# Gating kernel on two images: where the running sum's zeros lie, when GpSimd's tables are made, and which rows VectorE takes first

## The chip, the cores and the metric

The kernel runs on the 8 cores of one Trainium2 chip. Each core takes 2 of the 16 images; no core waits for another. The time is the device time of the slowest core, in microseconds; lower is better.

## The reference, cut to what matters

```python
x = x + conv(gn(x))                       # x: (16, 224, 224, 64) f32
# gn: 32 groups of 2 channels over an image, (g - mean) / sqrt(var + 1e-5)
g = conv2x2_stride2(gn(x), gating_kernel) # one value per 2x2 block: 112 x 112 = 12544 a picture
values, indices = top_k(g, 1254)          # per image
gate = zeros.at[indices].add(values)      # the chosen values, 0 elsewhere
conv = gn(x) * gate (each gate spread over its 2x2 block and all channels)
```

So every pixel is x * (1 + gate * scale of its group) + gate * offset of its group, which needs first the statistics of the whole image and then the 1254th largest gate of the whole image. Between two equal gates the one with the lower index is chosen.

## The kernel before, in words

**Tiles.** An image is cut into 16 bands by 8 strips, one for each of the 128 partitions. A partition holds 14 rows of 28 pixels; a row (`xbuf`, 128 x 1792 f32, 0.9175 MB) is one DMA. Two rows make a chunk of 7; an image has 7 chunks. `xbuf` has place for 24 of the 28 rows, so rows 0 to 3 of image 0 are given up for image 1's last rows and loaded a second time ("again", line 303) into the places of image 0's rows 4 to 7, once those are stored.

**Stages on a core.** (1) Image 0 is loaded; VectorE transposes, TensorE and ScalarE form sums, squares and gates, GpSimd forms those of five chunks. (2) The same for image 1, beside image 0's search for the 1254th gate: 17 rounds, each with three counts over 98 gates on VectorE (line 914), a sum over partitions on TensorE (`total`, line 652) and a few tiny operations on VectorE. (3) `choose(0)`, `combine(1)`, then image 1's search of 17 rounds, then `choose(1)`. (4) Rows are scaled and shifted and stored. GpSimd does its part of (4), chunks of image 0, from the start of (3) on.

**`choose(i)`** (lines 957 to 983) ranks gates that equal the 1254th: a count of them in each row (965), a running sum over the 7 rows (966, a scan whose two tensor inputs are `eq_rows` and `zeros`, both in SBUF), a running sum over the 98 gates (968, from PSUM and `zeros`), four small matmuls for what other partitions hold (658 to 662), and the chosen gates in `gate_pad` (983). TensorE turns these (669); ScalarE copies them for image 0 (518), VectorE for image 1 (1036).

**Tables.** A chunk's scale and its offset are one matmul each (685) of turned gates and statistics. VectorE reads its two straight from PSUM; GpSimd's are copied to SBUF by ScalarE (531). GpSimd's buffers `pool_tables` are two deep: the copy of table u waits for job u-2.

**Jobs.** `P_JOBS` lists GpSimd's 6 chunks and `V_JOBS` VectorE's 8, as (image, chunk). A job is 2 rows; a row is two multiplications (GpSimd 451, VectorE 997) and two additions (458, 1002) of 128 x 896.

**What sets the order.** Each engine runs its own list in order and waits on semaphores. For TensorE the list of tables is written out in `TABLES` and `POOL_TABLES_EARLY`: GpSimd's tables 0, 1 and 2 are made ahead of or within the second search, tables 3 to 5 after `turn_gates(1)`. All stores and second loads stand in SyncE's one queue in the order of `STORES` (a store of a row waits at line 308 or 310 for its engine, and whatever stands behind it waits too).

Of the kernel before, what the change touches and what calls it, by code (L numbers as in the profile page):

```python
# [25 lines left out]
ALU = mybir.AluOpType  # L26
# [8 lines left out]


P_JOBS = [(0, 2), (0, 3), (0, 4), (0, 5), (0, 0), (0, 1)]
V_JOBS = [(0, 6), (1, 1), (1, 0), (1, 2), (1, 3), (1, 4), (1, 5), (1, 6)]


TABLES = ["V", "V", "P", "P", "V", "P", "V", "V", "V", "V", "V"]
POOL_TABLES_EARLY = 3

STORES = [(0, 4), (0, 5), "again", (0, 6), "again", (0, 7), "again", (0, 12), (0, 8), "again", (0, 13), (0, 9), (1, 2), (1, 3),
          (0, 10), (1, 0), (1, 1), (0, 11), (1, 4), (1, 5), (0, 0), (1, 6), (1, 7), (0, 1), (1, 8), (0, 2), (1, 9),
          (1, 10), (0, 3), (1, 11), (1, 12), (1, 13)]

SECOND_ROWS = [2, 0, 3, 1, 4, 5, 6, 7, 8, 9]
FIRST_ROWS = [2, 3, 0, 1, 6, 7, 4, 5, 8, 9, 10, 11, 12, 13]
# [15 lines left out]
def gating_kernel(nc, x, weights, out):  # L65
    IMAGES, HEIGHT, WIDTH, CH = x.shape
    P = 128
    PA, PB = 16, 8
    ROWS = HEIGHT // PA
    CHUNKS = ROWS // 2  # L70
# [38 lines left out]
    MAGIC, MAGIC_BIT, I32_BITS = 2.0 ** 23, 24, 32  # L109
    ROUNDS = 1 + len(SHIFTS)  # L110

    JOBS_OF = {"P": P_JOBS, "V": V_JOBS}
    assert sorted(P_JOBS + V_JOBS) == [(i, c) for i in range(IMAGES) for c in range(CHUNKS)]
    assert TABLES.count("P") + POOL_TABLES_EARLY == len(P_JOBS) and TABLES.count("V") == len(V_JOBS)
    assert sorted(s for s in STORES if s != "again") == [(i, r) for i in range(IMAGES) for r in range(ROWS)]

    ctx = ExitStack()
    with ctx:
# [78 lines left out]
        squares2 = vector_ps[:, 128:128 + HALVES]  # L197
        steps4, later = (vector_ps[:, at:at + 4].bitcast(I32) for at in (132, 136))
        quad_out = vector_ps[:, 140:140 + QUADS]
        inverse_ps = vector_ps[:, 160:160 + GROUPS]  # L200
        equal, scanned, pooled_gates = (vector_ps[:, at:at + GATES] for at in (200, 300, 400))

# [369 lines left out]
        def _(pe):  # L572
# [167 lines left out]
            ties(0)  # L740
            combine(1, TURNED[1][1:])
            turn_gates(0)
            for j in (0, 1):
                pool_table(0, j)
            early = [(u, j) for u in range(1, POOL_TABLES_EARLY) for j in (0, 1)]
            for r in range(ROUNDS):
                total(1, r)
                if r and early:
                    pool_table(*early.pop(0))
            assert not early  # L750
            ties(1)
            turn_gates(1)
            made = {"P": POOL_TABLES_EARLY, "V": 0}
            for kind in TABLES:
                for j in (0, 1):
                    (pool_table if kind == "P" else vector_table)(made[kind], j)
                made[kind] += 1

        @engines.vector
        def _(dve):  # L760
# [14 lines left out]
            nc.vector.memset(identity[:], 0.0).then_inc(filled, 1)  # L775
            for t, v in ((row_before, 1.0), (band_same, 1.0), (band_before, 1.0), (combine_w, 0.0), (zeros, 0.0), *((t, 0.0) for t in eq_cum)):
                nc.vector.memset(t[:], v)
            for j in range(4):
                nc.vector.memset(steps4[:, j:j + 1], j)
            nc.vector.memset(units[:, 0:1], MAGIC)  # L780
# [109 lines left out]
            def combine(i):  # L890


                for c in POOLED[i]:
                    dve.wait_ge(pooled_parts, POOLED_CHUNKS.index((i, c)) + 1)
                    part = parts[:, c * PART:(c + 1) * PART].rearrange("p (n g) -> p n g", g=GROUPS)
                    chain(nc.vector.tensor_tensor(part, part, inverse_ps.unsqueeze(1).to_broadcast([P, BLOCKS, GROUPS]), ALU.mult))
                    nc.vector.tensor_reduce(rows(pooled_gates)[:, c], part, AX.X, ALU.add)

                dve.wait_ge(combine_done, i + 1)
                spread_gates = parts[:, (CHUNKS - 1) * PART:CHUNKS * PART]  # L900
                chain(nc.vector.transpose(spread_gates.rearrange("p (n v) -> p n v", v=SQ),
                                          combined_ps[i][:, 0:PART].rearrange("p (n v) -> p n v", v=SQ)))
                turned_gates = spread_gates.rearrange("p (n v) -> p v n", v=SQ)
                for some, at in ((rows(pooled_gates), POOLED_AT[i]), *((turned_gates, at) for at in TURNED_AT[i])):
                    ins = nc.vector.tensor_scalar(rows(gates[i][:, :])[:, at], some[:, at], shift[:, 0:1], None, ALU.add)
                ins.then_inc(combined, 1)
                dve.wait_ge(combined, i + 1)

            def search(i, between):
# [14 lines left out]
                with nc.allow_low_precision("0 or -1"):  # L924
                    chain(nc.vector.tensor_scalar(passed[i][:, :].bitcast(I32), total_ps[i][:, 1:2], float(TOP), -1.0, ALU.is_lt, ALU.mult))
                chain(xor_shifted(current[i][:, :], steps4, SHIFTS[0], passed[i][:, :].bitcast(I32).to_broadcast([P, 4])))
                for n, bit in enumerate(SHIFTS):
                    for j in range(1, 4 if bit else 2):
                        ins = counted(j, current[i][:, j:j + 1].bitcast(F32))
                    ins.then_inc(count_ready[i], 1)  # L930
                    if bit:

                        ready = mark(xor_shifted(later, steps4, SHIFTS[n + 1], current[i][:, 0:1].to_broadcast([P, 4])))
                        if bit < I32_BITS - MAGIC_BIT:

                            dve.wait_ge(step, ready)
                            ready = mark(xor_shifted(later, units[:, 0:1].bitcast(I32).to_broadcast([P, 4]), bit, later))
                    yield

                    dve.wait_ge(total_ready[i], n + 2)  # L940
                    if bit:

                        ready = mark(nc.vector.scalar_tensor_tensor(passing[i][:, :], total_ps[i], float(TOP), units[:, :], ALU.is_ge,  # L943
                                                                    ALU.mult, accum_out=passed[i][:, :]))
                        between()
                        dve.wait_ge(step, ready)

                        chain(xor_shifted(current[i][:, :], passed[i][:, :].bitcast(I32).to_broadcast([P, 4]), bit, later))
                    else:
                        with nc.allow_low_precision("0 or 1"):  # L950
                            ready = mark(nc.vector.tensor_scalar(later[:, 0:1], total_ps[i][:, 1:2], float(TOP), None, ALU.is_ge))
                        between()
                        dve.wait_ge(step, ready)

                        chain(nc.vector.tensor_tensor(current[i][:, 0:1], current[i][:, 0:1], later[:, 0:1], ALU.bitwise_xor))

            def choose(i):
# [27 lines left out]
            def apply(u, second):  # L985
# [9 lines left out]
                dve.wait_ge(scale_ready, u + 1)  # L995
                for w in (0, 1):
                    nc.vector.tensor_tensor(view(w), view(w), table(scale_ps[u % 2]), ALU.mult).then_inc(vec_scaled, 1)  # L997
                dve.wait_ge(offset_ready, u + 1)
                for w in (0, 1):

                    dve.wait_ge(vec_scaled, 4 * u + 2 * second + w + 1)
                    nc.vector.tensor_tensor(view(w), view(w), table(offset_ps[u % 2]), ALU.add).then_inc(vec_added, 1)  # L1002

            def nothing():
                pass
# [13 lines left out]
            first_search = search(0, nothing)  # L1019
            next(first_search)  # L1020
            for r in range(1, ROUNDS - ROUNDS_BESIDE_STATISTICS):
                next(first_search)
# [5 lines left out]
                pass  # L1028
            choose(0)
            combine(1)  # L1030
            for _ in search(1, nothing):
# [5 lines left out]
            for u in range(len(V_JOBS)):  # L1037
                for second in (0, 1):
                    apply(u, second)


# [15 lines left out]
```

## Time and profile before

| | us |
|---|---|
| median of 3 runs (lowest, highest) | 257.47 (253.95, 257.92) |
| the profiled execution: time of the slowest core | 254.74 |
| its span on the slowest core (core 1), first to last instruction | 252.8 |
| spans of all cores | 247.6 to 252.8 |
| busy: VectorE, GpSimd, TensorE, ScalarE | 186.3, 174.2, 139.0, 72.6 |

The busy share of a slice stands in tenths, 40 slices of 6.3 us; PEclk is TensorE's granted clock in tenths of full speed. All lines are one core's.

```profile
DVE  3324246566699785968976789996999999999910
POOL 4199998006894999993369999993499999950000
PEclk9999999998699999996575555555555555555555
DMA  5999999999999996000003399930199999999995
DMA xbuf<-x 31%; DVE xbuf L1002 13%; SPq L298 8%; DVE eq_cum L966 7%; DVE picked L914 4%; DVE xbuf L997 4%; PE tables_ps L685 4%; PE conv_ps L685 2%; PE column_ps L685 2%; PE conv_ps L643 2%; PE conv_ps L601 1%; PE tables_ps L616 1%; PE column_ps L584 1%; DVE current L918 1%; DVE passing L943 1%
L966 DVE TENSOR_TENSOR_SCAN eq_cum<-eq_rows,zeros 128x7 bf16<-128x7 bf16 x2 | 18.0, 9020 | 0.1
```

The last two lines are the chain that ended last, by line of the kernel, and the group of the two scans at line 966: busy time together, then the mean of one in ns.

### The profile page before, as it was taken

How to read it: one execution, taken by the hardware profiler on the slowest of the kernel's cores; microseconds unless marked ns; L12 is line 12 of the kernel's file. 1: busy time of each engine (PE TensorE's matmuls, PEld its weight loads, DVE VectorE, ACT ScalarE, POOL GpSimd, SP SyncE). 2: the span in 40 equal slices, each digit the busy share in tenths (PEclk: the TensorE clock that was granted, in tenths of full speed). 3: DMA queues.
4: the chain of work that ended last, by engine and by line, in shares of the span. 5: the costliest groups of instructions: out<-in, count | busy, mean ns of one | idle time of the engine just before them, and what ended most of it. 6: DMA issues, size and time to landing. Idle time of an engine off the chain costs nothing.

```text
span 252.7 us, 2587 instructions; the slowest of 8 cores (247.6 to 252.8 us)
## 1 busy us (share of the span) xinstructions
PE 139.0 (55%) x728; PEld 50.4 (20%) x728; DVE 186.3 (74%) x547; ACT 72.6 (29%) x186; POOL 174.2 (69%) x107
## 2 busy tenths in 40 slices
PE   0199877784969998873978110003985434550000
PEld 0043133232432322312332000002321100110000
DVE  3324246566699785968976789996999999999910
ACT  2148486682465775840030100000201000000000
POOL 4199998006894999993369999993499999950000
PEclk9999999998699999996575555555555555555555
DMA  5999999999999996000003399930199999999995
GB/s 109 240 272 289 289 273 280 283 260 268 281 272 266 276 272 172 6 0 1 0 0 66 114 235 247 253 103 0 30 235 334 364 346 351 348 353 354 352 354 214
DMA packets 8942, 55.35 MB, mean 219 GB/s; under 512 B 992, under 2 KB 1120, under 8 KB 8928
## 3 DMA queue, kind: packets, MB, share of 16 engines
q1 hardware_dynamic: 8784, 55.05, 75.1%
q10 hardware_dynamic: 144, 0.13, 0.4%
q8 instruction: 6, 0.10, 0.2%
q14 instruction: 8, 0.07, 0.1%
HBM read 29.49 MB, written 25.69 MB: 218 GB/s over the span
## 4 chain that ended last, share of the span: by engine, by line
DVE 35%; DMA 31%; PE 16%; SPq 8%; issue 5%; DVEq 0%; ACT 0%
DMA xbuf<-x 31%; DVE xbuf L1002 13%; SPq L298 8%; DVE eq_cum L966 7%; DVE picked L914 4%; DVE xbuf L997 4%; PE tables_ps L685 4%; PE conv_ps L685 2%; PE column_ps L685 2%; PE conv_ps L643 2%; PE conv_ps L601 1%; PE tables_ps L616 1%; PE column_ps L584 1%; DVE current L918 1%; DVE passing L943 1%
## 5 line engine op out<-in xcount | busy, mean ns | idle before, releaser
L825 DVE STREAM_TRANSPOSE turned<-xbuf 128x896 f32<-128x896 f32 x36 | 38.7, 1096 | 33.4 <-DMA xbuf<-x 31.7
L398 POOL TENSOR_TENSOR products<-xbuf,w_pixels 128x896 f32<-128x896 f32 x20 | 41.7, 2094 | 28.4 <-DMA xbuf<-x 27.0
L451 POOL TENSOR_TENSOR xbuf<-xbuf,products 128x896 f32<-128x896 f32 x24 | 44.8, 1891 | 13.7 <-ACT products L531 13.7
L482 ACT ACTIVATE unused<-turned 128x448 bf16<-128x448 f32 x70 | 39.6, 566 | 23.2 <-DVE turned L825 22.0
L458 POOL TENSOR_TENSOR xbuf<-xbuf,products 128x896 f32<-128x896 f32 x24 | 44.8, 1893 | 0.0
L584 PE MATMUL column_ps<-xbuf,share 128*32 128x448 f32 x224 | 29.4, 593 | 17.3 <-DMA xbuf<-x 17.2
L601 PE MATMUL conv_ps<-turned,group_w 128*64 128x224 f32 x288 | 35.8, 376 | 3.4 <-DVE turned L825 3.1
L410 POOL TENSOR_TENSOR products<-products 128x896 f32<-128x896 f32 x15 | 31.4, 2092 | 1.2
L914 DVE TENSOR_SCALAR_CACHE_REDUCE picked<-gates,current 128x98 bf16<-128x98 f32 x92 | 24.2, 312 | 1.1
L601 PEld LDWEIGHTS conv_ps<-turned,group_w 128*64 128x64 f32 x288 | 18.8, 140 | 29.6 <-DVE turned L825 13.2
L531 ACT ACTIVATE products<-tables_ps 128x448 f32<-128x448 f32 x12 | 6.4, 543 | 62.2 <-PE tables_ps L685 41.8
L507 ACT ACTIVATE pixel_squares<-xbuf 128x896 f32<-128x896 f32 x20 | 18.4, 944 | 16.0 <-DMA xbuf<-x 9.5
L685 PE MATMUL conv_ps<-pixel_squares 15*128 15x448 f32 x16 | 14.5, 1020 | 11.2 <-DVE xbuf L997 10.8
L685 PE MATMUL tables_ps<-first_spread,first_gate_t 15*128 15x448 f32 x26 | 20.0, 936 | 1.0 <-ACT products L531 0.5
L616 PE MATMUL tables_ps<-pixel_squares,share 128*32 128x448 f32 x80 | 18.5, 599 | 0.5 <-ACT pixel_squares L507 0.5
L966 DVE TENSOR_TENSOR_SCAN eq_cum<-eq_rows,zeros 128x7 bf16<-128x7 bf16 x2 | 18.0, 9020 | 0.1
L997 DVE TENSOR_TENSOR xbuf<-xbuf,tables_ps 128x896 f32<-128x896 f32 x16 | 16.6, 1078 | 1.4 <-PE tables_ps L685 1.4
L1002 DVE TENSOR_TENSOR xbuf<-xbuf,conv_ps 128x896 f32<-128x896 f32 x16 | 16.6, 1077 | 0.0
L1002 DVE TENSOR_TENSOR xbuf<-xbuf,column_ps 128x896 f32<-128x896 f32 x16 | 16.6, 1077 | 0.0
L997 DVE TENSOR_TENSOR xbuf<-xbuf,conv_ps 128x896 f32<-128x896 f32 x16 | 16.6, 1077 | 0.0
L482 ACT ACTIVATION_READ_ACCUMULATOR unused<-turned 128x1 f32 x70 | 13.1, 187 | 0.0
L652 PE MATMUL misc_ps<-count,ones_bf 128*128 128x4 bf16 (+1 forms) x17 | 3.2, 186 | 15.0 <-DVE picked L914 15.0
(146 smaller groups left out, 145.6 us busy)
## 6 DMA issues: line engine op xcount, KB each, us to landing
xbuf<-x SPq DMA_DIRECT2D x31, 896.0 KB, 36.4
out<-xbuf SPq DMA_DIRECT2D x28, 896.0 KB, 12.8
xbuf<-x SPq DMA_DIRECT2D x1, 448.0 KB
xbuf<-x SPq DMA_DIRECT2D x1, 336.0 KB
w_pixels<-L_conv_gating_kernel ACTq DMA_DIRECT2D x1, 128.0 KB, 6.3
xbuf<-x SPq DMA_DIRECT2D x1, 112.0 KB
```

Of the source, the lines that this page charges most:

```text
L398: return product(nc.gpsimd.tensor_tensor(pixels(t), x_part, w_pixels[:, second, w].unsqueeze(1).to_broadcast(shape), ALU.mult))
L451: nc.gpsimd.tensor_tensor(v, v, table(u, 0), ALU.mult).then_inc(pool_scaled, 1)
L458: nc.gpsimd.tensor_tensor(v, v, table(u, 1), ALU.add).then_inc(pool_added, 1)
L482: ins = nc.scalar.activation(unused[:, h].rearrange("p (m v) -> p m v", v=SQ), y[:, h], ACT.Square, accum_out=squares[:, h, k:k + 1])
L584: mm = nc.tensor.matmul(column_ps[j * SQ:(j + 1) * SQ, 0:QUARTER], share[:, 0:1].to_broadcast([P, SQ]), v[:, j * QUARTER:(j + 1) * QUARTER ...
L601: mm = nc.tensor.matmul(conv_ps[j % 2][h * P // 2:(h + 1) * P // 2, side * width:(side + 1) * width], group_w[:, row % 2, kw, h].rearrange ...
L685: return nc.tensor.matmul(ps[:, 0:PART], g, spread[i][rows, j].rearrange("p n g -> p (n g)"), start=True, stop=True)
L825: nc.vector.transpose(turned[:, kk % 2 * TURN:(kk % 2 + 1) * TURN], x_row(i, row)[:, side * TURN:(side + 1) * TURN]).then_inc(turn_ready, 1)
L914: return nc.vector.tensor_scalar(picked[i][:, j - 1], gates[i][:, :], candidate, None, ALU.is_ge, ALU.add, accum_out=count[i][:, j:j + 1])
L966: nc.vector.tensor_tensor_scan(eq_cum[i][:, 1:CHUNKS + 1], eq_rows[i][:, :], zeros[:, 0:CHUNKS], 0.0, ALU.add, ALU.max)\
L997: nc.vector.tensor_tensor(view(w), view(w), table(scale_ps[u % 2]), ALU.mult).then_inc(vec_scaled, 1)
L1002: nc.vector.tensor_tensor(view(w), view(w), table(offset_ps[u % 2]), ALU.add).then_inc(vec_added, 1)
```

## The change

Four things change. (1) Seven zeros are also written to PSUM (`zeros_ps`), and the scan of line 966 reads them instead of the zeros in SBUF. (2) In `combine`, the three additions of `shift` (line 905) become a form with one more addend, a zero that lies in SBUF where the values lie in PSUM and in PSUM where they lie in SBUF. (3) GpSimd's tables 1, 2 and 3 are all made within the second search, behind rounds 3, 4, 7, 8, 14 and 15. (4) `V_JOBS` begins with image 1's chunks and has (0, 6) seventh; `TABLES` and `STORES` follow. `search` loses an argument that did nothing, and the loop over VectorE's rows is written as a generator, which gives the same instructions.

```diff
-V_JOBS = [(0, 6), (1, 1), (1, 0), (1, 2), (1, 3), (1, 4), (1, 5), (1, 6)]
-TABLES = ["V", "V", "P", "P", "V", "P", "V", "V", "V", "V", "V"]
-POOL_TABLES_EARLY = 3
-STORES = [(0, 4), (0, 5), "again", (0, 6), "again", (0, 7), "again", (0, 12), (0, 8), "again", (0, 13), (0, 9), (1, 2), (1, 3),
+V_JOBS = [(1, 1), (1, 0), (1, 2), (1, 3), (1, 4), (1, 5), (0, 6), (1, 6)]
+TABLES_IN_ROUND = {3: ("P", 1, 0), 4: ("P", 1, 1), 7: ("P", 2, 0), 8: ("P", 2, 1), 14: ("P", 3, 0), 15: ("P", 3, 1)}
+TABLES = [("V", 0), ("V", 1), ("P", 4), ("V", 2), ("P", 5), ("V", 3), ("V", 4), ("V", 5), ("V", 6), ("V", 7)]
+STORES = [(0, 4), (0, 5), "again", (0, 6), "again", (0, 7), "again", (0, 8), "again", (1, 2), (0, 9), (1, 3),
...
+        zeros_ps = vector_ps[:, 500:500 + CHUNKS]
...
             for r in range(ROUNDS):
                 total(1, r)
-                if r and early:
-                    pool_table(*early.pop(0))
+                if r in TABLES_IN_ROUND:
+                    make_table(*TABLES_IN_ROUND[r])
             ties(1)
             turn_gates(1)
...
+            nc.vector.memset(zeros_ps, 0.0)
...
-                for some, at in ((rows(pooled_gates), POOLED_AT[i]), *((turned_gates, at) for at in TURNED_AT[i])):
-                    ins = nc.vector.tensor_scalar(rows(gates[i][:, :])[:, at], some[:, at], shift[:, 0:1], None, ALU.add)
+                for some, at, zero in ((rows(pooled_gates), POOLED_AT[i], zeros[:, 0:1]),
+                                       *((turned_gates, at, zeros_ps[:, 0:1]) for at in TURNED_AT[i])):
+                    o = rows(gates[i][:, :])[:, at]
+                    ins = nc.vector.scalar_tensor_tensor(o, some[:, at], shift[:, 0:1], zero.unsqueeze(2).to_broadcast(list(o.shape)),
+                                                         ALU.add, ALU.add)
...
-                nc.vector.tensor_tensor_scan(eq_cum[i][:, 1:CHUNKS + 1], eq_rows[i][:, :], zeros[:, 0:CHUNKS], 0.0, ALU.add, ALU.max)\
+                nc.vector.tensor_tensor_scan(eq_cum[i][:, 1:CHUNKS + 1], eq_rows[i][:, :], zeros_ps, 0.0, ALU.add, ALU.max)\
```

TensorE's list within the second search, before: the counts' sums (652) and four tables (685) behind the first rounds.

```order
L652 MATMUL misc_ps<-count1,ones_bf 128x1 [waits count_ready1]
L652 MATMUL misc_ps<-count1,ones_bf 128x4 [waits count_ready1]
L685 MATMUL tables_ps<-first_spread,first_gate_t 128x448 [waits spread_ready,gate_copied0,tables_copied]
L652 MATMUL misc_ps<-count1,ones_bf 128x4 [waits count_ready1]
L685 MATMUL tables_ps<-first_spread,first_gate_t 128x448 [waits spread_ready,gate_copied0,tables_copied]
...
L652 MATMUL misc_ps<-count1,ones_bf 128x4 [waits count_ready1] x11
L652 MATMUL misc_ps<-count1,ones_bf 128x1 [waits count_ready1]
L658 MATMUL misc_ps<-count1,ones_bf 128x1 [waits ties_ready1]
```

And its last rounds now (651 and 684 are the same two lines in the changed kernel):

```order
L651 MATMUL misc_ps<-count1,ones_bf 128x4 [waits count_ready1] x6
L684 MATMUL tables_ps<-first_spread,first_gate_t 128x448 [waits spread_ready,gate_copied0,tables_copied]
L651 MATMUL misc_ps<-count1,ones_bf 128x4 [waits count_ready1]
L684 MATMUL tables_ps<-first_spread,first_gate_t 128x448 [waits spread_ready,gate_copied0,tables_copied]
L651 MATMUL misc_ps<-count1,ones_bf 128x1 [waits count_ready1]
L657 MATMUL misc_ps<-count1,ones_bf 128x1 [waits ties_ready1]
```

Two tables more stand within the search, one ahead of the last sum of three counts and one ahead of the sum of the last, single count.

TensorE's list after `turn_gates(1)`, before:

```order
L669 MATMUL misc_ps<-identity,gate_pad 128x128
L685 MATMUL tables_ps<-first_spread,first_gate_t 128x448 [waits spread_ready,gate_copied0]
L685 MATMUL column_ps<-first_spread,first_gate_t 128x448 [waits spread_ready,gate_copied0]
L685 MATMUL conv_ps1<-pixel_squares 128x448 [waits spread_ready,gate_copied1]
L685 MATMUL conv_ps0<-pixel_squares 128x448 [waits spread_ready,gate_copied1]
L685 MATMUL tables_ps<-first_spread,first_gate_t 128x448 [waits spread_ready,gate_copied0,tables_copied] x4
```

And now:

```order
L668 MATMUL misc_ps<-identity,gate_pad 128x128
L684 MATMUL tables_ps<-pixel_squares 128x448 [waits spread_ready,gate_copied1]
L684 MATMUL column_ps<-pixel_squares 128x448 [waits spread_ready,gate_copied1]
L684 MATMUL conv_ps1<-pixel_squares 128x448 [waits spread_ready,gate_copied1]
L684 MATMUL conv_ps0<-pixel_squares 128x448 [waits spread_ready,gate_copied1]
L684 MATMUL tables_ps<-first_spread,first_gate_t 128x448 [waits spread_ready,gate_copied0,tables_copied] x2
L684 MATMUL tables_ps<-pixel_squares 128x448 [waits spread_ready,gate_copied1,vec_scaled]
```

`pixel_squares` holds image 1's statistics and turned gates, `first_spread` and `first_gate_t` image 0's. VectorE's first table now waits for `gate_copied1`, the copy of the turned gates of image 1; GpSimd's table 3 (two of the four rows marked x4 before) is gone from here.

In SyncE's queue, by the lists above, the first store of a VectorE row stood before ahead of the stores of (0, 8) and (0, 9) and of the fourth second load. Now it stands behind the store of (0, 8) and that load.

## Rows read from the trace of the kernel before

**Rows 1.** Waits from 140 us on: engine and line, releaser, us in total, times, longest.

```profile
PE misc_ps L658 <- DVE eq_cum L966: 19.1, 1, 19.1
```

**Rows 2.** Timeline of VectorE, core 1: start, us, line, operation, [idle before].

```profile
122.87 0.28 DVE L966 TENSOR_TENSOR_SCAN eq_cum<-eq_rows,zeros 128x7 bf16<-128x7 bf16 x1
...
156.60 17.64 DVE L966 TENSOR_TENSOR_SCAN eq_cum<-eq_rows,zeros 128x7 bf16<-128x7 bf16 x1
...
178.78 2.08 DVE L997 TENSOR_TENSOR xbuf<-xbuf,tables_ps 128x896 f32<-128x896 f32 x2 [1.36 <-PE tables_ps L685]
...
240.66 2.08 DVE L1002 TENSOR_TENSOR xbuf<-xbuf,conv_ps 128x896 f32<-128x896 f32 x2
```

**Rows 3.** Timeline of GpSimd, core 1.

```profile
163.16 3.71 POOL L458 TENSOR_TENSOR xbuf<-xbuf,products 128x896 f32<-128x896 f32 x2
...
170.50 3.71 POOL L458 TENSOR_TENSOR xbuf<-xbuf,products 128x896 f32<-128x896 f32 x2
181.59 3.73 POOL L451 TENSOR_TENSOR xbuf<-xbuf,products 128x896 f32<-128x896 f32 x2 [7.37 <-ACT products L531]
...
222.09 3.72 POOL L458 TENSOR_TENSOR xbuf<-xbuf,products 128x896 f32<-128x896 f32 x2
```

**Rows 4.** Timelines of VectorE and GpSimd, core 0.

```profile
154.67 13.61 DVE L966 TENSOR_TENSOR_SCAN eq_cum<-eq_rows,zeros 128x7 bf16<-128x7 bf16 x1
...
175.62 3.73 POOL L451 TENSOR_TENSOR xbuf<-xbuf,products 128x896 f32<-128x896 f32 x2 [7.38 <-ACT products L531]
```

**Rows 5.** Timeline of SyncE's queue, core 1: DMA issues.

```profile
160.17 0.58 SPq L303 DMA_DIRECT2D xbuf<-x  x1
182.89 1.19 SPq L312 DMA_DIRECT2D out<-xbuf  x2
184.12 2.14 SPq L303 DMA_DIRECT2D xbuf<-x  x1
186.88 56.42 SPq L312 DMA_DIRECT2D out<-xbuf  x22
```

**Rows 6.** Stretches of core 1: busy of the engines, granted clock, DMA share, GB/s.

```profile
131.70:133.60 1.90, 1.90 (x4) 0.60 (x4) 1.20 (x10) 0.00 (x0) 1.90 (x2) 0.50 0.00 0
167.00:182.80 15.80, 6.26 (x20) 3.56 (x21) 13.39 (x14) 0.98 (x2) 8.43 (x5) 0.50 0.02 10
210.00:220.00 10.00, 5.59 (x7) 1.49 (x6) 10.00 (x11) 0.00 (x0) 10.00 (x6) 0.50 1.02 349
```

**Rows 7.** VectorE and GpSimd beside each other from 66 us, core 1.

```profile
66.13 0.15 DVE L865 TENSOR_SCALAR mean<-misc_ps 128x32 f32<-128x32 f32 x1
68.95 0.19 DVE L876 TENSOR_TENSOR norm<-tables_ps,spare 128x32 f32<-128x32 f32 x1
76.58 0.59 DVE L905 TENSOR_SCALAR gates<-parts,shift 128x28 f32<-128x28 f32 x2
129.44 0.39 DVE L905 TENSOR_SCALAR gates<-parts,shift 128x42 f32<-128x42 f32 x2
66.09 2.09 POOL L410 TENSOR_TENSOR products<-products 128x896 f32<-128x896 f32 x1
68.35 2.08 POOL L398 TENSOR_TENSOR products<-xbuf,w_pixels 128x896 f32<-128x896 f32 x1 [0.17 <-DMA xbuf<-x]
74.85 2.08 POOL L410 TENSOR_TENSOR products<-products 128x896 f32<-128x896 f32 x1
```

**Rows 8.** Timeline of TensorE within the second search, core 1.

```profile
131.77 1.85 PE L685 MATMUL tables_ps<-first_spread,first_gate_t 15*128 15x448 f32 x2
...
154.03 0.19 PE L652 MATMUL misc_ps<-count,ones_bf 128*128 128x4 bf16 x1 [1.29 <-DVE picked L914]
155.04 0.19 PE L652 MATMUL misc_ps<-count,ones_bf 128*128 128x1 bf16 x1 [0.82 <-DVE picked L914]
```

**Rows 9.** From the turned gates to the first row, core 1: VectorE's copy, TensorE's tables.

```profile
177.00 0.42 DVE L1036 COPY pixel_squares<-misc_ps 128x256 f32<-128x256 f32 x1 [0.78 <-PE misc_ps L669]
...
176.89 1.11 PE L685 MATMUL tables_ps<-first_spread,first_gate_t 15*128 15x448 f32 x1
```

More of the change, by code:

```diff
@@ L37 @@
 P_JOBS = [(0, 2), (0, 3), (0, 4), (0, 5), (0, 0), (0, 1)]
-V_JOBS = [(0, 6), (1, 1), (1, 0), (1, 2), (1, 3), (1, 4), (1, 5), (1, 6)]
-TABLES = ["V", "V", "P", "P", "V", "P", "V", "V", "V", "V", "V"]
-POOL_TABLES_EARLY = 3
-STORES = [(0, 4), (0, 5), "again", (0, 6), "again", (0, 7), "again", (0, 12), (0, 8), "again", (0, 13), (0, 9), (1, 2), (1, 3),
-          (0, 10), (1, 0), (1, 1), (0, 11), (1, 4), (1, 5), (0, 0), (1, 6), (1, 7), (0, 1), (1, 8), (0, 2), (1, 9),
-          (1, 10), (0, 3), (1, 11), (1, 12), (1, 13)]
+V_JOBS = [(1, 1), (1, 0), (1, 2), (1, 3), (1, 4), (1, 5), (0, 6), (1, 6)]
+TABLES_IN_ROUND = {3: ("P", 1, 0), 4: ("P", 1, 1), 7: ("P", 2, 0), 8: ("P", 2, 1), 14: ("P", 3, 0), 15: ("P", 3, 1)}
+TABLES = [("V", 0), ("V", 1), ("P", 4), ("V", 2), ("P", 5), ("V", 3), ("V", 4), ("V", 5), ("V", 6), ("V", 7)]
+STORES = [(0, 4), (0, 5), "again", (0, 6), "again", (0, 7), "again", (0, 8), "again", (1, 2), (0, 9), (1, 3),
+          (1, 0), (0, 10), (1, 1), (1, 4), (0, 11), (1, 5), (1, 6), (0, 0), (1, 7), (1, 8), (0, 1), (1, 9), (1, 10), (0, 2),
+          (1, 11), (0, 12), (0, 3), (0, 13), (1, 12), (1, 13)]
 SECOND_ROWS = [2, 0, 3, 1, 4, 5, 6, 7, 8, 9]
@@ L110, in gating_kernel @@
     ROUNDS = 1 + len(SHIFTS)
-    JOBS_OF = {"P": P_JOBS, "V": V_JOBS}
     assert sorted(P_JOBS + V_JOBS) == [(i, c) for i in range(IMAGES) for c in range(CHUNKS)]
-    assert TABLES.count("P") + POOL_TABLES_EARLY == len(P_JOBS) and TABLES.count("V") == len(V_JOBS)
     assert sorted(s for s in STORES if s != "again") == [(i, r) for i in range(IMAGES) for r in range(ROWS)]
@@ L742, in _, with make_table @@
             turn_gates(0)
+            def make_table(kind, u, j):
+                (pool_table if kind == "P" else vector_table)(u, j)
             for j in (0, 1):
-                pool_table(0, j)
-            early = [(u, j) for u in range(1, POOL_TABLES_EARLY) for j in (0, 1)]
+                make_table("P", 0, j)
             for r in range(ROUNDS):
                 total(1, r)
-                if r and early:
-                    pool_table(*early.pop(0))
-            assert not early
+                if r in TABLES_IN_ROUND:
+                    make_table(*TABLES_IN_ROUND[r])
             ties(1)
             turn_gates(1)
-            made = {"P": POOL_TABLES_EARLY, "V": 0}
-            for kind in TABLES:
+            for kind, u in TABLES:
                 for j in (0, 1):
-                    (pool_table if kind == "P" else vector_table)(made[kind], j)
-                made[kind] += 1
+                    make_table(kind, u, j)
         @engines.vector
@@ L903, in combine, with search @@
                 turned_gates = spread_gates.rearrange("p (n v) -> p v n", v=SQ)
-                for some, at in ((rows(pooled_gates), POOLED_AT[i]), *((turned_gates, at) for at in TURNED_AT[i])):
-                    ins = nc.vector.tensor_scalar(rows(gates[i][:, :])[:, at], some[:, at], shift[:, 0:1], None, ALU.add)
+                for some, at, zero in ((rows(pooled_gates), POOLED_AT[i], zeros[:, 0:1]),
[3 more added lines that the diff above has]
+                                                         ALU.add, ALU.add)
                 ins.then_inc(combined, 1)
                 dve.wait_ge(combined, i + 1)
-            def search(i, between):
+            def search(i):
                 def counted(j, candidate):
@@ L944, in search @@
                                                                     ALU.mult, accum_out=passed[i][:, :]))
-                        between()
                         dve.wait_ge(step, ready)
@@ L951, in search @@
                             ready = mark(nc.vector.tensor_scalar(later[:, 0:1], total_ps[i][:, 1:2], float(TOP), None, ALU.is_ge))
-                        between()
                         dve.wait_ge(step, ready)
@@ L997, in apply @@
                     nc.vector.tensor_tensor(view(w), view(w), table(scale_ps[u % 2]), ALU.mult).then_inc(vec_scaled, 1)
+                    yield
                 dve.wait_ge(offset_ready, u + 1)
@@ L1002, in apply, with all_rows @@
                     nc.vector.tensor_tensor(view(w), view(w), table(offset_ps[u % 2]), ALU.add).then_inc(vec_added, 1)
+                    yield
+            def all_rows():
+                for u in range(len(V_JOBS)):
+                    for second in (0, 1):
+                        yield from apply(u, second)
             def nothing():
@@ L1018, in _ @@
             combine(0)
-            first_search = search(0, nothing)
+            first_search = search(0)
             next(first_search)
@@ L1030, in _ @@
             combine(1)
-            for _ in search(1, nothing):
+            for _ in search(1):
                 pass
@@ L1036, in _ @@
             nc.vector.tensor_copy(gate_t[1], gate_ps[1]).then_inc(gate_copied[1], 1)
-            for u in range(len(V_JOBS)):
-                for second in (0, 1):
-                    apply(u, second)
+            for _ in all_rows():
+                pass
 def kernel(x, L0_conv_gating_kernel):
```

## The prediction, made before the changed kernel ran

> **What bounds the kernel now.** I read the spans of all cores first: 247.6 to 252.8, so core 1 sets the time and all cores tell the same story. Then the page's slices: every engine but VectorE and GpSimd rests in the last third, the DMA engines rest from about 101 to 133 us and again in two slices from about 170 on, and after that they are full to the end. Then the chain of waits, whose one odd entry is a scan of 7 elements with 7% of the span. Last the timelines around it.
>
> The wait is plain: TensorE sits 19.1 us for one scan [rows 1]. The same scan takes 0.28 us in the first search's `choose` and 17.64 in the second's [rows 2]. It ends at 156.60 + 17.64 = 174.24. GpSimd's last addition of its third job ends at 170.50 + 3.71 = 174.21, and GpSimd then idles 7.37 us to 181.59, for a table that TensorE makes only after `turn_gates(1)` [rows 3]. Core 0 says the same: its scan ends at 168.28, its GpSimd falls idle at 175.62 - 7.38 = 168.24 [rows 4]. So the scan ends when GpSimd stops, not after some time of its own. It has two tensor inputs in SBUF, and 156.60 to 174.21 is 9.6 GpSimd instructions of 1.84 us (3.71 is a pair's), all issued without a pause. On rows 3 and 4 I take the cause to be that this scan is kept out as long as GpSimd has work queued.
>
> What hangs behind it: VectorE's rows start at 178.78 and end at 240.66 + 2.08 = 242.74 [rows 2], 63.96 us for 16 rows, 4.00 a row. SyncE's queue last sends a load at 160.17 and nothing until 182.89, since a store of VectorE's first row stands ahead of GpSimd's finished row (0, 8) [rows 5]; from 167.0 to 182.8 the DMA moves 10 GB/s [rows 6]. From 182.89 on 2 + 1 + 22 = 25 transfers remain [rows 5], at 349 GB/s [rows 6]. A row of 0.9175 MB takes 2.63 us at that rate, 25 take 65.7; the actual end at 252.8 is 69.9 after 182.89, so 4.2 us go to filling, the one load among them and the last landing. VectorE is done 10 us before the end: **the end is set by when the 25 transfers begin**.
>
> **The change part by part.**
>
> *Zeros in PSUM (line 966).* The scan then has one tensor input in SBUF and one in PSUM, which is what VectorE's rows have, and these run 2.08 a pair beside GpSimd [rows 2, 3]. Bounds: it falls to the unhindered 0.28, a gain of 17.36, or it stays locked out (a rival below). I take 17.36, by the nearest rows. The write of the 7 zeros is one tiny operation at the very start, where the kernel waits for its first load.
>
> The Trainium skill has a rule on this (SBUF — State Buffer, section "Who interferes with whom"): two SBUF inputs on VectorE contend with a reading GpSimd instruction, and the later one is held until the first finishes. Held for one instruction, the wait would be at most about 1.9 us and this part would be worth at most that; the 17.64 of rows 2 does not agree with the length.
>
> *Tables within the search.* A table takes TensorE 1.85 us there [rows 8], at a granted clock of 0.50, the 1.2 GHz level [rows 6]; between two totals it idles 1.29, and a total takes 0.19 [rows 8]. So a round with a table lasts the 1.90 of the first stretch in rows 6 (TensorE busy 1.90 of 1.90) in place of 1.29 + 0.19 = 1.48: + 0.42. The four tables that were there stay four and only move. Of the two new ones, that behind round 14 costs 0.42. That behind round 15 stands ahead of the total of a single count, due 155.04 - 154.03 = 1.01 after its predecessor [rows 8]: + 0.89. Together + 1.31 on the path. TensorE does not wait in there: table 3's matmuls need table 2's copies, which need GpSimd's first job. Jobs of 4 x 3.68 = 14.7 us run back to back, so the first ended at 174.2 - 29.4 = 144.8, long before round 14 (about 152.6). ScalarE copies table 3 when job 2 of 6 ends, at 159.5, and has nothing queued that is needed earlier.
>
> What it buys: GpSimd's fourth job starts at 174.2 and not at 181.59, and its last ends at 222.09 + 3.72 - 7.4 = 218.4 [rows 3]. Off the path: VectorE ends later.
>
> *VectorE's first table.* It used to begin at 176.89; it is now image 1's and waits for VectorE's own copy, which ends at 177.00 + 0.42 = 177.42 [rows 9]: + 0.53. Its second is made 1.85 later, just within the 2.08 of the first two multiplications. GpSimd's table 5 stands ahead of VectorE's fourth pair on TensorE and waits until 174.2 plus a copy; VectorE needs that pair 24 us after its start, at about 187: hidden.
>
> *Line 905.* Two additions of 28 values from SBUF took 0.59 beside GpSimd at 76.58 (the GpSimd instruction ends at 76.93), two of up to 42 took 0.39 with GpSimd idle [rows 7]. So 0.2 at most comes back in `combine(0)`; a third operand may cost 0.1 in each. I count zero, and 0.3 either way.
>
> *Order of rows and stores.* The store of (0, 8) and the fourth second load no longer stand behind VectorE's first row. (0, 8) is done at 163.16 + 3.71 = 166.87 [rows 3], so the 25 transfers begin there and not at 182.89: **16.0 earlier**.
>
> **The sum.** VectorE: - 17.36 + 1.31 + 0.53 = - 15.5, rows from 163.3 to 227.2. GpSimd and VectorE then finish a row each 1 / (1/4.00 + 1/7.35) = 2.59 us against 2.63 of DMA, so the queue is just fed. DMA: 166.87 + 69.9 = 236.8. By VectorE alone, last row at 227.2, plus 2.63 and the 4.2 of filling and landing, 234.1. The later one counts: span 236.8. The profiled execution took 254.74 for 252.8, 1.9 around the span: **238.7**. It stands 2.7 below the median of 257.47, and the same 16.0 off the median gives 241.5. I name **239.5**.
>
> **The rivals.**
>
> *A, the lock stays (slower).* If any VectorE instruction between the scan and the copy at 1036 is still kept out by GpSimd, the wait is longer than before, because GpSimd now has its fourth job's table and does not pause at 174.2 but at 174.2 + 14.7 = 188.9. VectorE's rows would start at 188.9 + (178.78 - 174.24) + 0.53 = 194.0, end at 257.9, and with 6.8 behind them and 1.9 around the span the time is 266.6. For it: these operations (971 to 983, 1036) ran at 174 to 177 with GpSimd idle, so their forms are unproven there. Against it: PSUM to SBUF took 0.15, and PSUM with SBUF to SBUF 0.19, beside GpSimd's 2.09 and 2.08 [rows 7]. It decides from the first blocked instruction. 4%.
>
> *B, the long scan has another cause,* and only the one-instruction hold is lifted. The Trainium skill's rule above is the case for it. The scan would shrink by at most 1.9, a GpSimd instruction [rows 7], and VectorE's rows start at 178.78 - 1.9 + 1.3 + 0.5 = 178.7 as before, but the stores of (0, 8) and (0, 9) and a load go out ahead: the end is then 242.7 + 6.8 = 249.5, the time 251. Two cores with under 0.05 us between the scan's end and GpSimd's speak against it [rows 2 to 4]. 3%.
>
> *C, the gain is partly given back to a hungry queue.* Before, VectorE was 10 us ahead of the DMA at the end; now feed and drain are 2.59 to 2.63, and seven stores of GpSimd rows stand ahead of finished VectorE rows. If each lets the queue run dry for 1 us, 7 come back: 246 against the profiled execution, to 249 with the median's 2.7. 8%.
>
> *D, nothing measurable:* something I do not see takes the place of the stall, 252 to 257. 2%.
>
> **How the numbers follow.** Forecast 83%. Range: low, both added costs hidden and the full 17.4, or the end set by VectorE alone (234.1 + 1.9 = 236.0), 235.5; high, half of C, 238.7 + 3.5, with the median's 2.7, 245. What lies outside is A, B, D, the worse half of C and some 7% of the forecast, about 20%. A measurement of this kernel tells 2% (5.1 us) from no change: below 252.3 lie the forecast, B and C, 94%; within 2%, D, 2%; slower, A, 4%.
>
> **What would show it.** The second scan takes about 0.3 us; VectorE's first row starts near 163 and ends near 227; GpSimd shows no idle between its third and fourth job and ends near 218; rounds with a table last 1.90 and the last one too; SyncE issues (0, 8) near 167; the DMA is full from there to the end near 237. A scan or a copy that ends with GpSimd at 188.9 would be A; 16 us of scan B; gaps in DMA after 176 C. It would be wrong most cheaply if the DMA rate in the store stage fell with both cores of a pair starting earlier beside second loads.

## The result and the profile after

| | before | after |
|---|---|---|
| median, us (lowest, highest; runs) | 255.71 (253.17, 257.92; 4) | 237.47 (235.2, 239.24; 4) |
| ratio, 95% interval | | 0.934 (0.919 to 0.948) |
| profiled execution, time; span of its slowest core | 254.74; 252.8 (core 1) | 238.23; 236.2 (core 7) |

Faster: by the ratio, 17 us. The prediction was 239.5, in a range of 235.5 to 245.0.

The cores of one execution differ by up to 23 us in when they reach the end of the first search (e2), and another core is the slowest in each execution. So I count every core from one instruction that all have, the scan of the first `choose`. Before, core 1 runs 252.8 - 122.87 = 129.9 us from there to its end [rows 2]; the mean of its eight cores is 130.3. After, core 7 runs 236.2 - 122.28 = 113.9, the mean is 113.6. That mean, **from scan to end**, is good to about half a us (three executions of the changed kernel gave 113.6, 113.0 and 113.0), and the experiments are read by it. Some executions fell into a slow state that shows mostly ahead of the first scan, so the times of the experiments below are those of the fast executions alone.

Slices of the changed kernel, as in the table of before (tenths busy; GB/s under DMA):

```profile
DVE  3404235575587988888789776965999999999930
POOL 4099999400589299899941999999999999998000
PEclk9999999999959999999958755555555555555555
DMA  5999999999999998200000054889989999999996
GB/s 83 233 261 301 341 327 314 319 288 264 251 251 269 272 290 247 79 0 3 1 0 0 0 155 114 249 248 243 244 285 379 352 341 353 352 345 352 350 355 261
```

GpSimd's second pause is gone, and the two slices in which the DMA rested are gone with it.

Timeline of VectorE, core 7: the search's last rounds, the scan, the first and the last rows; they answer to [rows 2, 9].

```profile
153.98 0.16 DVE L945 SCALAR_TENSOR_TENSOR passing<-misc_ps,units 128x4 bf16<-128x4 f32 x1 [0.43 <-PE misc_ps L651]
...
155.88 0.17 DVE L952 TENSOR_SCALAR tables_ps<-misc_ps 128x1 int32<-128x1 f32 x1 [1.18 <-PE misc_ps L651]
...
157.22 0.17 DVE L966 TENSOR_TENSOR_SCAN eq_cum<-eq_rows,tables_ps 128x7 bf16<-128x7 bf16 x1
157.31 0.35 DVE L968 TENSOR_TENSOR_SCAN tables_ps<-tables_ps,zeros 128x98 f32<-128x98 f32 x1
...
160.14 0.42 DVE L1043 COPY pixel_squares<-misc_ps 128x256 f32<-128x256 f32 x1 [0.78 <-PE misc_ps L668]
162.51 2.08 DVE L997 TENSOR_TENSOR xbuf<-xbuf,tables_ps 128x896 f32<-128x896 f32 x2 [1.95 <-PE tables_ps L684]
```

The scan takes 0.17 us, with GpSimd busy all the while. The waits for TensorE of 0.43 and 1.18 us stand where the kernel before has none and 0.28: the 1.3 more are the price of the tables behind rounds 14 and 15, and 1.95 in place of 1.36 is that of the wait for the copy.

GpSimd and SyncE's queue, core 7; they answer to [rows 3, 5].

```profile
162.05 3.74 POOL L457 TENSOR_TENSOR xbuf<-xbuf,products 128x896 f32<-128x896 f32 x2
...
169.41 3.74 POOL L457 TENSOR_TENSOR xbuf<-xbuf,products 128x896 f32<-128x896 f32 x2
173.09 3.74 POOL L450 TENSOR_TENSOR xbuf<-xbuf,products 128x896 f32<-128x896 f32 x2
...
165.81 0.56 SPq L311 DMA_DIRECT2D out<-xbuf  x1
166.41 0.58 SPq L302 DMA_DIRECT2D xbuf<-x  x1
167.04 59.99 SPq L311 DMA_DIRECT2D out<-xbuf  x23
```

Job 3 ends at 173.1 and job 4 follows at once. The last 25 transfers (1 + 1 + 23) begin at 165.81, as soon as row (0, 8) is done, and end at 236.2: 70.4 us. The DMA moves 244 and 285 GB/s in the first two slices of that stretch, and 341 to 379 in the nine behind them.

### The profile page after: what moved, and what is told of

Same layout as the page of the kernel before. It is cut to its first block, busy times and chain, and to the rows that moved or that the text cites. A ratio compares the mean times of both kernels' runs of the same rounds, so it can differ in the third digit from the quotient of the medians.

```text
span 236.2 us, 2588 instructions; the slowest of 8 cores (227.9 to 236.2 us)
## 1 busy us (share of the span) xinstructions
PE 141.5 (60%) x728; PEld 50.4 (21%) x728; DVE 168.7 (71%) x548; ACT 72.8 (31%) x186; POOL 174.1 (74%) x107
## 4 chain that ended last, share of the span: by engine, by line
DVE 33%; PE 26%; DMA 16%; SPq 13%; issue 7%; DVEq 0%
DMA xbuf<-x 16%; DVE xbuf L1003 14%; SPq L297 12%; PE tables_ps L684 5%; DVE picked L916 5%; PE conv_ps L600 5%; DVE xbuf L997 5%; PE column_ps L583 5%; PE tables_ps L615 4%; PE conv_ps L684 2%; PE column_ps L684 2%; SPq L294 1%; DVE tables_ps L896 1%; DVE parts L895 1%; PE misc_ps L651 1%
## 5 line engine op out<-in xcount | busy, mean ns | idle before, releaser
L397 POOL TENSOR_TENSOR products<-xbuf,w_pixels 128x896 f32<-128x896 f32 x20 | 41.6, 2090 | 31.1 <-DMA xbuf<-x 29.7
L824 DVE STREAM_TRANSPOSE turned<-xbuf 128x896 f32<-128x896 f32 x36 | 38.7, 1096 | 33.6 <-DMA xbuf<-x 30.2
L684 PE MATMUL tables_ps<-first_spread,first_gate_t 15*128 15x448 f32 x26 | 21.6, 943 | 5.8 <-DVE xbuf L997 4.1
L583 PEld LDWEIGHTS column_ps<-xbuf,share 128*32 128x32 f32 x224 | 4.8, 110 | 26.2 <-DMA xbuf<-x 13.1
```

Of the source, the lines that this page charges most:

```text
L397: return product(nc.gpsimd.tensor_tensor(pixels(t), x_part, w_pixels[:, second, w].unsqueeze(1).to_broadcast(shape), ALU.mult))
L583: mm = nc.tensor.matmul(column_ps[j * SQ:(j + 1) * SQ, 0:QUARTER], share[:, 0:1].to_broadcast([P, SQ]), v[:, j * QUARTER:(j + 1) * QUARTER ...
L684: return nc.tensor.matmul(ps[:, 0:PART], g, spread[i][rows, j].rearrange("p n g -> p (n g)"), start=True, stop=True)
L824: nc.vector.transpose(turned[:, kk % 2 * TURN:(kk % 2 + 1) * TURN], x_row(i, row)[:, side * TURN:(side + 1) * TURN]).then_inc(turn_ready, 1)
```

## The experiments

**e1: the zeros alone.** The kernel before, and only the zeros in PSUM:

```diff
+            nc.vector.memset(zeros_ps, 0.0)
...
-                nc.vector.tensor_tensor_scan(eq_cum[i][:, 1:CHUNKS + 1], eq_rows[i][:, :], zeros[:, 0:CHUNKS], 0.0, ALU.add, ALU.max)\
+                nc.vector.tensor_tensor_scan(eq_cum[i][:, 1:CHUNKS + 1], eq_rows[i][:, :], zeros_ps, 0.0, ALU.add, ALU.max)\
```

> The kernel before with one thing changed: the scan of line 966 reads its zeros from PSUM. Theory 1 (the scan's lock-out was the whole loss, and the end is set by when the last 25 transfers begin): second scan 0.17 us, VectorE's rows start about 17.4 us earlier, the store of (0, 12) goes out near 165 and (0, 8) near 167, GpSimd still finds its fourth table made in time (at about 166, wanted at 174) and has no 7.4 us gap; time 17 to 18.5 us below before, as good as the changed kernel or up to 1.5 us better, since two tables fewer stand within the search. Theory 2 (the early table and the new order carry part of the gain): GpSimd still pauses after its third job, and the time stays 3 to 8 us above the changed kernel.

Times 235.99 and 238.88, ratio 0.930 (0.894 to 0.967) to the kernel before on that chip. From scan to end 113.6, the same as the changed kernel; the scan takes 0.17, GpSimd has no pause after its third job on any core. Theory 2 is out: **the seven zeros are the whole gain**, and the early table and the new order add nothing that can be seen. VectorE's rows start 38.7 us after the first scan, 1.5 earlier than the changed kernel's 40.25.

Its cores 3 and 4 stand out: 115.3 and 114.9 against a mean of 113.1 (111.2 to 114.2) on the other six, and VectorE's rows start 1.6 us later there. On core 3 GpSimd starts early and the two additions of line 905 (907 here) are held:

```profile
118.73 2.08 DVE L907 TENSOR_SCALAR gates<-parts,shift 128x42 f32<-128x42 f32 x2
```

**e2: the changed kernel again,** on the chip of e1, e3 and e4.

> The changed kernel once more, on the same chip as its variants, as the thing to compare with. Both theories: ratio to before 0.93, 237 us.

One time, 238.51, where the kernel before had 253.43 and 256.96: 0.935. From scan to end 113.0.

**e3: no table in the way.** The edit, on top of e1 and line 905's new form:

```diff
+            def half_table(u, j, h):
...
+                at = slice(h * PART // 2, (h + 1) * PART // 2)
+                mm = nc.tensor.matmul((pool_scale_ps, pool_offset_ps)[j][:, at], g,
+                                      spread[0][rows, j].rearrange("p n g -> p (n g)")[:, at], start=True, stop=True)
...
-                    pool_table(*early.pop(0))
+                    half_table(*early.pop(0))
```

> e1 with the additions of line 905 in the changed kernel's form, and each table that stands within the second search made as two matmuls of 224 columns in two rounds (0.93 us each, less than the 1.29 us TensorE idles in a round). If a table costs what the prediction said, no round lasts more than 1.48 us, VectorE's rows start 1.7 us earlier than in e1, near 159.5, and if the end hangs on when the last transfers begin, the time is 0 to 1.5 us below e1's; if the end hangs on VectorE it falls by the whole 1.7.

Times 235.53 to 238.43 (three), ratio 0.930 (0.897 to 0.963). VectorE's rows start 36.7 after the first scan: 1.6 us earlier than on the six cores of e1 without a hold, 3.6 earlier than the changed kernel's. Four tables at 0.42 are 1.7, so a table within the search does cost what was reckoned. From scan to end 111.9: 1.1 less than those six cores of e1 (1.6 less than all its eight, but the rest comes from line 905, which e3 changes too), 1.0 to 1.7 less than the changed kernel. Against the changed kernel less than half of what VectorE wins reaches the end. The first of the 25 transfers begins 2.8 to 2.9 us earlier, but that moves one row: on core 0 the load behind (0, 8) goes out 44.3 after the first scan, in the changed kernel 44.1 (core 7). e3 has the shortest mean from scan to end of the versions that do the whole work, by a margin that the runs' times alone do not show.

**e4: line 905 undone.** The changed kernel with the old `tensor_scalar` in `combine`.

> The changed kernel with the additions of line 905 in their old form. From cores 0, 2 and 7 of the kernel before, where GpSimd's first row starts just ahead of them: the two additions that read SBUF take 2.0 to 3.6 us instead of 0.4, each held for one GpSimd instruction, on the cores where GpSimd is early, and 0.4 on the others. Theory 1 (end set by the transfers, which begin with GpSimd's row (0, 8)): the time changes by less than 1 us. Theory 2 (VectorE sets the end): up to 3.2 us slower if the slowest core is one of those.

Times 240.45 to 242.02 (three), 0.946 (0.929 to 0.964). They stand above e2's one time, but nothing behind the first scan shows it. Held on cores 1 and 4 (2.01 and 2.03 us), 0.39 elsewhere. From scan to end: held cores 111.8 and 112.7, mean of all 112.7, against 113.0 for e2. The hold costs nothing that can be seen here, where GpSimd's row (0, 8) opens the last transfers; in e1, where VectorE's first row stands ahead of it in the queue, the held cores end some 2 us later. Each is two cores beside six that scatter by 3 us.

**e5: only the zeros back in SBUF** in the changed kernel.

> The changed kernel with only the scan's zeros back in SBUF. Theory 1 (the scan is kept out while GpSimd runs instructions back to back, whatever their number): the scan starts near 158 on a core like the profiled one and ends with GpSimd's fourth job, some 31 us later; VectorE's rows start near 194 and the time is 260 to 270, slower than before, as rival A priced it. Theory 2 (the scan is held for one instruction and the rest of the old 17.6 us had another cause): the scan takes under 2 us or stays at 17.6, and the time is under 258.

One time, 269.21, the kernel before 257.03 and 260.73; from scan to end 140.8 for 130.3: **slower than before**. VectorE, GpSimd and SyncE's queue, core 0:

```profile
161.60 30.48 DVE L966 TENSOR_TENSOR_SCAN eq_cum<-eq_rows,zeros 128x7 bf16<-128x7 bf16 x1
...
201.13 3.73 POOL L450 TENSOR_TENSOR xbuf<-xbuf,products 128x896 f32<-128x896 f32 x2 [9.09 <-ACT products L530]
...
170.66 0.60 SPq L302 DMA_DIRECT2D xbuf<-x  x1
201.31 12.51 SPq L311 DMA_DIRECT2D out<-xbuf  x6
```

The scan ends at 192.08, GpSimd falls idle at 201.13 - 9.09 = 192.04, now after four jobs. All eight cores show 30.5 to 31.1 us. Rival A had priced this mechanism at 266.6. Theory 1 holds. The last 25 transfers begin as early as in the changed kernel, 43.8 us after the first scan, but SyncE's queue then waits 30 us for VectorE's first row: the new order alone opens the queue and does not fill it, and the early table only lengthens the wait.

**e6: pauses in GpSimd's stream.** The kernel before, zeros in SBUF, with

```diff
                         nc.gpsimd.tensor_tensor(v, v, table(u, 0), ALU.mult).then_inc(pool_scaled, 1)
+                        pool.wait_ge(pool_scaled, 4 * u + 2 * second + w + 1)
```

and the same behind the additions.

> The kernel before, zeros in SBUF, with GpSimd made to wait for the end of each of its row instructions before it starts the next, a pause of about 0.1 us (as between its products, which are 2.10 long and 2.18 apart). Theory 1a (the scan gets in at the first pause, however short): the scan takes 2 us or less instead of 17.6, and the rows start about 16 us earlier in spite of GpSimd's being some 5% slower. Theory 1b (it gets in only when GpSimd has nothing at all to do): it ends with GpSimd's third job again, 17 to 20 us.

One run, 238.53, beside 257.03 and 260.73. The scan on core 2, and two steps of GpSimd's stream on core 7:

```profile
149.17 0.95 DVE L968 TENSOR_TENSOR_SCAN eq_cum<-eq_rows,zeros 128x7 bf16<-128x7 bf16 x1
...
156.71 3.83 POOL L459 TENSOR_TENSOR xbuf<-xbuf,products 128x896 f32<-128x896 f32 x2
160.62 3.84 POOL L451 TENSOR_TENSOR xbuf<-xbuf,products 128x896 f32<-128x896 f32 x2
```

A pair lasts 3.91 from start to start in place of 3.67, with about 0.08 between its parts, and the scan takes 0.46 to 0.95 us on the eight cores. Theory 1a: it needs a pause, and a very short one does. From scan to end 114.3, 0.7 more than the changed kernel, for a GpSimd that is 6% slower.

**e7 and e8: other instructions at the same place.** The changed kernel with three probes ahead of the scan, in e7 the copy below, in e8 the addition in its place:

```diff
+                if i:
+                    for _ in range(3):
+                        chain(nc.vector.tensor_copy(spare[:, :], mean[:, :]))
+                        chain(nc.vector.tensor_tensor(spare[:, :], mean[:, :], var[:, :], ALU.add))
```

> The changed kernel with three more VectorE instructions ahead of the scan in the second choose, each waiting for the one before: a copy of 128 x 32 f32 from SBUF to SBUF, one tensor input. If such a copy is held for one GpSimd instruction, as the additions of line 905 were on cores 0, 2 and 7 before (3.6 and 2.0 us for two), the three take at most 1.9 us each and some 4 to 5.6 together. If any contact with GpSimd lasts until it pauses, the first takes about 30 us.

> As e7, with an addition of two 128 x 32 f32 tensors that both lie in SBUF in place of the copy. If it is the second tensor input in SBUF that is kept out until GpSimd pauses, and nothing about scans, the first takes about 30 us and the other two 0.2 each, and the time is 262 to 270. If it is the scan's own doing, they take at most 1.9 us each.

263.53 and 268.86, one run each. By tile, core 3 of each: count, then shortest, median and longest in ns:

```profile
L968 DVE COPY spare<-mean x3: 181/182/30428, 155.3 to 185.9; 128x32 f32<-128x32 f32 x3
```

```profile
L968 DVE TENSOR_TENSOR spare<-mean,var x3: 191/193/30720, 160.9 to 191.9; 128x32 f32<-128x32 f32 x3
```

In both the first waits 30 us, until GpSimd pauses (at 185.66 and 191.56), and the other two take 0.18 and 0.19. For e8 that was expected. For e7 it was not: I had expected one GpSimd instruction of hold for each copy. It is neither the scan nor the second input alone: a one-input copy from SBUF to SBUF is kept out just as long.

**e9: less work on VectorE.** Eight additions of its third and fourth jobs cut to 64 values, so those rows are not fully shifted.

> The changed kernel with VectorE's additions of its third and fourth jobs, 8 instructions of 128 x 896, cut to one block of 64 values each (so those rows are not fully shifted): about 7.5 us less work on VectorE, the same 28 stores. Counted from the first choose's scan to the end of a core, where the changed kernel takes 113.0 to 113.6 on the mean of the cores and its rows end at 104.2. Theory 1 (the transfers set the end): rows end near 96.7, the core's end stays at 112 to 113.6. Theory 2 (VectorE sets it): the end falls to about 106.

One time, 236.3, beside 251.32 to 254.28 (five). The cut additions on core 1 take 0.34 a pair for 2.08:

```profile
179.35 0.34 DVE L1004 TENSOR_TENSOR xbuf<-xbuf,column_ps 128x64 f32<-128x64 f32 x2
```

VectorE's rows end 97.3 after the first scan in place of 104.2, the cores end at 113.3: the same. Theory 2 is out.

**e10: two stores fewer,** those of (1, 12) and (1, 13).

> The changed kernel without the stores of (1, 12) and (1, 13), the last two rows of image 1 in the queue (they are computed and not written). Theory 1 (transfers): two rows of 2.63 us less, the end falls by 5.2, to about 108, still after VectorE's rows. Theory 2 (VectorE): the last stored row is computed 8 us before the last one, and the end falls by 8 or stands at VectorE's own end, 104 to 105.

From scan to end 108.85, 4.2 to 4.7 less; two transfers at 2.63 would be 5.2. Theory 1: **the transfers set the end**, though 0.5 to 1 us of the 5.2 is missing and its source is not shown.

**e11: an earlier start for GpSimd,** on top of e3:

```diff
-            combine(1, TURNED[1][1:])
+            combine(1, TURNED[1][1:2])
             turn_gates(0)
+            combine(1, TURNED[1][2:3])
             for j in (0, 1):
                 pool_table(0, j)
+            combine(1, TURNED[1][3:])
```

> e3 (zeros and line 905 as in the changed kernel, tables within the search in halves) with turn_gates(0) and GpSimd's first two tables moved ahead of the last matmuls of combine(1), for which VectorE is not yet ready. GpSimd's first row starts about 2 us earlier against the first choose's scan, (0, 8) and with it the last 25 transfers too; VectorE's search starts up to 1 us later. Theory 1 (transfers set the end): 1.5 to 2 us below e3, that is 110 from scan to end. Theory 2 (VectorE): no gain, or 1 us lost.

**e12: the changed kernel, on the same chip.**

> The changed kernel on the same chip as e11, to compare with: 0.93 of the kernel before, 113 to 113.6 us from scan to end. By theory 1 e11 is 3 us (1.3%) below it, by theory 2 2 to 3 us from the tables in halves alone.

Times of e11 236.45 and 238.83, of e12 235.48, where before had 251.32 to 254.28; from scan to end 113.6 and 113.0. The gain of e3 is gone: theory 1 missed by 3.6 us, and theory 2's loss of at most 1 was 1.6. GpSimd's first row came 6.1 us after the first scan on the mean of the cores in place of 6.8, and VectorE's rows 38.6 in place of e3's 36.7. VectorE was not left alone by the move: it now waits for the last matmuls of `combine(1)`, which stand behind the two tables. TensorE and VectorE, core 0 of e11, then core 4:

```profile
121.50 1.77 PE L686 MATMUL tables_ps<-first_spread,first_gate_t 15*128 15x448 f32 x4
123.19 1.02 PE L644 MATMUL conv_ps<-parts,combine_w 128*128 128x448 f32 x2
124.25 0.65 DVE L918 STREAM_TRANSPOSE parts<-conv_ps 128x448 f32<-128x448 f32 x1 [1.12 <-PE conv_ps L644]
```

```profile
122.87 1.70 PE L644 MATMUL conv_ps<-parts,combine_w 128*128 128x448 f32 x2
124.50 3.35 PE L686 MATMUL tables_ps<-first_spread,first_gate_t 15*128 15x448 f32 x4
127.78 1.86 PE L644 MATMUL conv_ps<-parts,combine_w 128*128 128x448 f32 x2
129.68 0.65 DVE L918 STREAM_TRANSPOSE parts<-conv_ps 128x448 f32<-128x448 f32 x1 [3.80 <-PE conv_ps L644]
```

The clock while core 0 and then core 4 make these tables (last three columns: granted clock, DMA share, GB/s):

```profile
121.50:123.20 1.70, 1.70 (x6) 0.67 (x5) 1.59 (x3) 0.54 (x1) 0.00 (x0) 1.00 0.00 0
```

```profile
124.50:127.90 3.40, 3.40 (x6) 1.28 (x5) 1.35 (x3) 0.55 (x2) 0.82 (x1) 0.50 0.00 0
```

On six cores GpSimd's first two tables take 1.77 to 1.98 us, as in the changed kernel (1.76 on core 7), and VectorE waits 0.4 to 1.6. On cores 2 and 4 TensorE's clock is still at the 1.2 GHz level: the tables take 3.35, VectorE waits 3.8, and the cores end at 116.3 and 116.5. On core 4 TensorE runs without a pause from 120.5 to 129.6 and stays at that level; why is open. The six other cores end at 112.6 on the mean, 0.3 less than e12, though their last 25 transfers begin 42.2 after the first scan in place of 43.6. As in e3 the row that opens them early is VectorE's (0, 12). So theory 1 holds for the amount to be moved (e10) and not, us for us, for when the first of it begins.

## Why the prediction was right, point by point

| step | predicted, us | measured, us |
|---|---|---|
| second scan | 0.28 | 0.17 |
| two more tables in the search | + 1.31 | + 1.32 |
| VectorE's first table | + 0.53 | + 0.59 |
| VectorE's rows start, from the first scan | - 15.5 | - 15.5 |
| the last 25 transfers begin | - 16.0 | - 16.5 |
| they take | 69.9 | 70.4 |
| span of a core | - 16.0 | - 16.0 (mean of eight: - 16.7) |
| line 905 | 0, 0.3 either way | 0 here, up to 3.25 hidden |

The second row is 157.22 - 122.28 = 34.94 from scan to scan after, against 156.60 - 122.87 = 33.73 before [rows 2], + 1.21, and 0.11 more because the first scan is shorter by that. Row 4 is the mean of the eight cores (55.7 and 40.25). Rows 5 to 7 compare the two slowest cores (60.0 and 43.5 from the first scan to the first of the 25 transfers); on the mean of the eight the transfers begin 16.2 earlier. The 0.5 beyond the 16.0 is GpSimd's own start, 6.7 after the first scan on core 7 and 7.25 on core 1.

*What bounds the kernel.* Right that the transfers bound it, and shown twice: 6.9 us less of VectorE moved the end by nothing (e9), two transfers fewer moved it by most of their own time (e10). That the end is set by when the 25 begin is too strong. It holds while both engines feed the queue: in e5 they begin 43.8 after the first scan and the core ends at 140.8, and in e3 and e11 only one row goes out earlier and most of that is lost.

*Zeros in PSUM.* Right in mechanism, 0.1 short in size: the 0.28 of [rows 2] was not unhindered. It ran from 122.87 to 123.15, and GpSimd's instructions beside it ended at 121.29 + 1.83 = 123.12 (core 1 before):

```profile
121.29 1.83 POOL L426 TENSOR_TENSOR pixel_squares<-diagonal,norm 128x448 f32<-128x448 f32 x2 [5.11 <-DVE norm L882]
```

With the zeros in PSUM the first scan takes 0.17 too.

*That the scan waits for a pause, not for one instruction.* Shown by e5, where it waits through 16 to 17 instructions, and by e6, where a pause of 0.08 us lets it in. The Trainium skill's rule (SBUF — State Buffer, section "Who interferes with whom") names the right pair of engines and the right forms of instruction (two SBUF inputs; `copy` and `tensor_scalar`); in its length, one instruction, the measurements of e5, e7 and e8 differ from it, and they decide. Rival B is out with e1.

*Tables in the search.* Right; but it was given as a price for what it buys, and the runs say that it buys nothing at the end: e1, with neither the early fourth table nor the new order, has the same 113.6.

*Order of rows and stores.* I named it as the cause of the 16.0: the step was right in size and not in its cause. The order alone does not give the gain (e5), and by e1 it is not needed: with the scan free, VectorE has (0, 12) done by the time GpSimd has (0, 8), and the queue opens as early in the old order. What the order seems to do is protect against a late VectorE: the hold that goes with 2 us in e1 goes with none in e4.

*Line 905, the mis-sized term.* I read it on core 1, where it costs at most 0.2. On cores 0, 2 and 7 of the kernel before the two additions took 3.56, 3.64 and 2.02 us instead of 0.39:

```profile
124.32 3.56 DVE L905 TENSOR_SCALAR gates<-parts,shift 128x42 f32<-128x42 f32 x2
```

(core 0, where GpSimd's row instructions begin at 124.14 and 125.98 and the third at 127.81). It depends on whether GpSimd begins before or after them, which each core's loads decide. It cost nothing before, because the scan's wait swallowed it: cores 0 and 2 had a scan of 13.6 and core 7 of 15.5, not 17.6. Freed of the scan, it shows (e1).

*The rivals.* A did not happen, and e5, e7 and e8 show that its price was about right (266.6 foretold; 263.5 to 269.2 came): one VectorE instruction of the wrong form in that place is enough. C did not happen: the page has the DMA at 9 tenths or more from the 31st slice to the last but one, and from there core 7 moves 341 to 379 GB/s. The DMA was not full from the first of the 25 on, as I had written, but from some 11 us later; the 70.4 us hold that, as the 69.9 of before did.

A copy with its result in PSUM was not held. Core 1 before, with GpSimd's product from 68.35 to 70.43 beside it [rows 7]:

```profile
69.61 0.18 DVE L881 COPY tables_ps<-norm 128x32 f32<-128x32 f32 x1
```

## What to carry to other kernels

Look through every VectorE instruction that runs beside a busy GpSimd for two tensor inputs in SBUF, or for a copy or `tensor_scalar` from SBUF to SBUF, and put one operand or the result in PSUM; where none can be moved, give GpSimd a short wait between its instructions (one run, e6). The counts of the search need nothing of the kind: they go from SBUF to SBUF with a sum written beside, and take 0.31 to 0.32 us beside GpSimd. Making GpSimd's stream denser before that is done makes the kernel slower. And when two cores have the same code, read both before putting a term at zero.

## What the runs showed of the hardware that I had not expected

- A held VectorE instruction is not let in between two GpSimd instructions that follow each other without a pause: 16 to 17 of them passed it (e5). A pause of 0.08 us is enough (e6).
- A one-input copy of 128 x 32 f32 from SBUF to SBUF is held as long as an instruction with two inputs: 30.4 and 30.7 us (e7, e8).
- The two additions of line 905 were let in after the first and the second instruction of a GpSimd run (core 0, above), each held for one instruction. No held instruction that I read was let in further into a run. Why the first boundaries of a run differ stays open: the starts there are 1.84 us apart like all others.
- On two of e11's eight cores TensorE stayed at the 1.2 GHz level and two tables took 3.35 us for 1.77. On core 4 the granted clock was 0.50 over 9.1 us in which TensorE was busy throughout.
